# Two issue orders in a transformer block kernel: loads of cross attention, and the tile loop of the expert router

### What is the reference?

```python
# L0_ffn: every expert chooses its k = 512 best tokens out of 2048
scores = softmax(xt @ Wr, axis=-1)             # xt: (2048, 256), Wr: (256, 8)
G, idx = top_k(scores.T, k)
X_in = xt[idx]
...
# L1_xattn: 32 batches, 16 heads of 16, 64 queries, 256 keys
q = (query @ Wq.T + bq).reshape(B, T, H, D).transpose(0, 2, 1, 3)
k = (key @ Wk.T + bk).reshape(B, S, H, D).transpose(0, 2, 1, 3)
v = (value @ Wv.T + bv).reshape(B, S, H, D).transpose(0, 2, 1, 3)
scores = einsum('bhtd,bhsd->bhts', q, k) * scale + attn_mask[None, None]
scores = where(key_padding_mask[:, None, None, :], -inf, scores)
probs = softmax(scores, axis=-1)
out = einsum('bhts,bhsd->bhtd', probs, v).transpose(0, 2, 1, 3).reshape(B, T, E)
return out @ Wo.T + bo
```

### What does the change do?

In the cross attention, SyncE issues padding row and keys of batch n ahead of the values of batch n-2; waits and buffers are the same ones. In the router, all 16 normalised tiles get a place of their own (so the normalisation waits for nothing), transposes go through four PSUM banks and four SBUF buffers, with the logits of a tile two tiles behind its transposes; the logits of all tiles lie in one PSUM bank that VectorE copies once at the end. The loops are written out, and the normalised tiles are stored in four transfers of four tiles.

```diff
--- before.py
+++ after.py
@@ -1104,8 +1104,8 @@
         iota = s.sb("iota", [P, P])
         tok = s.sb("tok", [P, NT, 2])
         reset = s.sb("reset", [P, E, NT])
-        xn = s.sb("xn", [P, 2, D])
-        xT = s.sb("xT", [P, 2, DC, P])
+        xn = s.sb("xn", [P, NT, D])
+        xT = s.sb("xT", [P, 4, DC, P])
         lg = s.sb("lg", [P, NT, E])
         mx = s.sb("mx", [P, NT])
         pr = s.sb("pr", [P, E, NT])
@@ -1133,14 +1133,14 @@
         infoC = s.sb("infoC", [P, E, NT, SC, 5], BF16)
         hot = s.sb("hot", [P, 2, NT, P], BF16)
         part = s.sb("part", [P, 2, SC, 2])
-        ps_x = s.ps("ps_x", [P, 2, 512])
-        ps_l = s.ps("ps_l", [P, 2, 512])
-        ps_c = s.ps("ps_c", [P, 2, 512])
+        ps_x = s.ps("ps_x", [P, 4, 512])
+        ps_l = s.ps("ps_l", [P, 512])
+        ps_c = s.ps("ps_c", [P, 1, 512])
         ps_t = s.ps("ps_t", [P, 2, 512])
         names = ("w_in xn_ready xT_made xT_ready lg_made lg_used dve_step max_sub exped cnt_ready cnt_made "
                  "hot_ready tab_made tab_used scan_in scan_made").split()
         m = {n: s.sem(n) for n in names}
-        xn_out = [s.sem(f"xn_out{p}") for p in range(2)]
+        xn_out = s.sem("xn_out")
         x_out, w_in = s.sem("x_out"), s.sem("early_w_in")
         xi_in = [s.sem(f"xi_in{e}") for e in range(2)]
         NB = 30
@@ -1153,44 +1153,39 @@
             sp.dma_start(iota[:], a["rt_iota"].partition_broadcast(P)).then_inc(m["w_in"], 16)
             sp.dma_start(tok[:], a["rt_tok"]).then_inc(m["w_in"], 16)
             sp.dma_start(reset[:], a["rt_reset"].partition_broadcast(P)).then_inc(m["w_in"], 16)
-            with sp.Fori(0, NT // 2) as g:
-                for p in range(2):
-                    sp.wait_ge(m["xn_ready"], g * 2 + p + 1)
-                    sp.dma_start(xn_scr[g * 2 + p], xn[:, p]).then_inc(xn_out[p], 16)
+            for g in range(NT // 4):
+                sp.wait_ge(m["xn_ready"], g * 4 + 4)
+                sp.dma_start(xn_scr[g * 4:g * 4 + 4].rearrange("i p d -> p i d"), xn[:, g * 4:g * 4 + 4]).then_inc(xn_out, 16)
             sp.dma_start(out_scr.rearrange("(i p) d -> p i d", p=P), X[:]).then_inc(x_out, 16)
             for e in range(2):
                 expert_weights(sp, a, early, e, w_in)
                 sp.dma_start(early["b2"][:, e], a["L0_ffn_b2"][e].partition_broadcast(P)).then_inc(w_in, 16)
-            for p in range(2):
-                sp.wait_ge(xn_out[p], NT * 8 + 16)
+            sp.wait_ge(xn_out, NT * 4)
             sp.wait_ge(x_out, 16)
             sp.wait_ge(w_in, 128)
 
         @block.tensor
         def _(pe):
             pe.wait_ge(m["w_in"], 64)
-            def turn(i, p):
+            def turn(i):
                 pe.wait_ge(m["xn_ready"], i + 1)
+                if i >= 4:
+                    pe.wait_ge(m["xT_ready"], i - 3)
+                for c in range(DC):
+                    mm = nc.tensor.transpose(ps_x[:, i % 4, c * P:(c + 1) * P], xn[:, i, c * P:(c + 1) * P], ident)
+                mm.then_inc(m["xT_made"], 1)
+
+            def logits(i):
                 pe.wait_ge(m["xT_ready"], i + 1)
                 for c in range(DC):
-                    mm = nc.tensor.transpose(ps_x[:, p, c * P:(c + 1) * P], xn[:, p, c * P:(c + 1) * P], ident)
-                mm.then_inc(m["xT_made"], 1)
-
-            def logits(i, p):
-                pe.wait_ge(m["xT_ready"], i + 3)
-                pe.wait_ge(m["lg_used"], i + 1)
-                for c in range(DC):
-                    mm = nc.tensor.matmul(ps_l[:, p, 0:E], xT[:, p, c, :], wr[:, c, :], start=(c == 0), stop=(c == DC - 1))
+                    mm = nc.tensor.matmul(ps_l[:, i * E:(i + 1) * E], xT[:, i % 4, c, :], wr[:, c, :], start=(c == 0), stop=(c == DC - 1))
                 mm.then_inc(m["lg_made"], 1)
 
-            turn(0, 0)
-            with pe.Fori(0, NT // 2 - 1) as g:
-                for p in range(2):
-                    turn(g * 2 + p + 1, 1 - p)
-                    logits(g * 2 + p, p)
-            turn(NT - 1, 1)
-            logits(NT - 2, 0)
-            logits(NT - 1, 1)
+            for i in range(NT + 2):
+                if i < NT:
+                    turn(i)
+                if i >= 2:
+                    logits(i - 2)
             ones = consts[:, C_ONES]
             with pe.Fori(0, ROUNDS // 3) as g:
                 for r in range(3):
@@ -1213,42 +1208,24 @@
 
         @block.scalar
         def _(act):
-            act.sem_inc(m["xT_ready"], 2)
-            with act.Fori(0, NT // 2) as g:
-                for p in range(2):
-                    act.wait_ge(m["xT_made"], g * 2 + p + 1)
-                    nc.scalar.copy(xT[:, p], ps_x[:, p, 0:DC * P]).then_inc(m["xT_ready"], 1)
+            for i in range(NT):
+                act.wait_ge(m["xT_made"], i + 1)
+                if i >= 4:
+                    act.wait_ge(m["lg_made"], i - 3)
+                nc.scalar.copy(xT[:, i % 4], ps_x[:, i % 4, 0:DC * P]).then_inc(m["xT_ready"], 1)
             act.wait_ge(m["max_sub"], 1)
             nc.scalar.activation(lg[:], lg[:], ACT.Exp).then_inc(m["exped"], 1)
 
         @block.vector
         def _(dve):
-            dve.sem_inc(m["lg_used"], 2)
             dve.sem_inc(m["tab_used"], 2)
-            for p in range(2):
-                dve.sem_inc(xn_out[p], 16)
             dve.wait_ge(m["w_in"], 64)
-
-            def normalise(g, p):
-                i = g * 2 + p
-                dve.wait_ge(xn_out[p], g * 16 + 16)
-                dve.wait_ge(m["lg_used"], i + 1)
-                nc.vector.tensor_scalar(xn[:, p], X[:, i, :], mean_rstd[:, i, 0:1], mean_rstd[:, i, 1:2],
+            for i in range(NT):
+                nc.vector.tensor_scalar(xn[:, i], X[:, i, :], mean_rstd[:, i, 0:1], mean_rstd[:, i, 1:2],
                                         ALU.subtract, ALU.mult).then_inc(m["xn_ready"], 1)
-
-            def keep(i, p):
-                dve.wait_ge(m["lg_made"], i + 1)
-                nc.vector.tensor_scalar(lg[:, i, :], ps_l[:, p, 0:E], 1.0, None, ALU.mult).then_inc(m["lg_used"], 1)
-
-            normalise(0, 0)
-            with dve.Fori(0, NT // 2 - 1) as g:
-                for p in range(2):
-                    normalise(g + p, 1 - p)
-                    keep(g * 2 + p, p)
-            normalise(NT // 2 - 1, 1)
-            keep(NT - 2, 0)
-            keep(NT - 1, 1)
-            dve.wait_ge(m["lg_used"], NT + 2)
+            dve.wait_ge(m["lg_made"], NT)
+            nc.vector.tensor_copy(lg[:].rearrange("p i e -> p (i e)"), ps_l[:, 0:NT * E]).then_inc(m["lg_used"], 1)
+            dve.wait_ge(m["lg_used"], 1)
             step = Chain(dve, m["dve_step"])
 
             def do(ins):
@@ -1374,8 +1351,7 @@
         @block.gpsimd
         def _(pool):
             pool.sem_inc(m["tab_made"], 2)
-            for p in range(2):
-                pool.wait_ge(xn_out[p], NT * 8 + 16)
+            pool.wait_ge(xn_out, NT * 4)
             for e in range(2):
                 pool.wait_ge(m["tab_used"], e + 3)
                 for c in range(SC):
@@ -1641,7 +1617,7 @@
             sp.dma_start(bq[:], a["ca_bq"]).then_inc(m["w_in"], 16)
             for e in range(2):
                 sp.dma_start(am[e * S:(e + 1) * S], a["fside_SxS2_0"]).then_inc(m["w_in"], 16)
-            for n in range(NP):
+            def keys(n):
                 t, p = divmod(n, 2)
                 if t:
                     sp.wait_ge(m["pad_ready"], n - 1)
@@ -1649,15 +1625,24 @@
                 if t:
                     sp.wait_ge(m["s_made"], n - 1)
                 sp.dma_start(kT[:, p], kT_scr[t, p]).then_inc(kT_in[p], 16)
-                if n == 1:
-                    sp.dma_start(wo[:], a["L1_xattn_WoT"].rearrange("(c p) f -> p c f", p=P)).then_inc(m["wo_in"], 16)
-                    sp.dma_start(bv[:], a["ca_bv"]).then_inc(m["wo_in"], 16)
-                    sp.dma_start(sel[:], a["ca_sel"]).then_inc(m["wo_in"], 16)
-                    sp.dma_start(own[:], a["ca_own"]).then_inc(m["wo_in"], 16)
-                    sp.dma_start(bo[:], a["ca_bo"].partition_broadcast(P)).then_inc(m["wo_in"], 16)
+
+            def vals(n):
+                t, p = divmod(n, 2)
                 if t:
                     sp.wait_ge(m["pv_made"], n - 1)
                 sp.dma_start(v[:, p], v_scr[t, p]).then_inc(v_in[p], 16)
+
+            keys(0)
+            keys(1)
+            sp.dma_start(wo[:], a["L1_xattn_WoT"].rearrange("(c p) f -> p c f", p=P)).then_inc(m["wo_in"], 16)
+            sp.dma_start(bv[:], a["ca_bv"]).then_inc(m["wo_in"], 16)
+            sp.dma_start(sel[:], a["ca_sel"]).then_inc(m["wo_in"], 16)
+            sp.dma_start(own[:], a["ca_own"]).then_inc(m["wo_in"], 16)
+            sp.dma_start(bo[:], a["ca_bo"].partition_broadcast(P)).then_inc(m["wo_in"], 16)
+            for n in range(2, NP + 2):
+                if n < NP:
+                    keys(n)
+                vals(n - 2)
 
         @block.tensor
         def _(pe):
```

### What does the profiler show before the change?

The page is one execution under the profiler, slowest core; times in us unless marked ns, Lnnn a source line. Parts: engine busy times, 40 slices in busy tenths (PEclk is TensorE's granted clock), DMA queues, the critical chain, the costliest instruction groups (busy, mean ns, idle before and its releaser), DMA issues. The chain is left out here.

```text
span 2066.6 us, 34023 instructions
## 1 busy us (share of the span) xinstructions
PE 1496.8 (72%) x12979; PEld 1038.9 (50%) x12983; DVE 1065.7 (52%) x2303; ACT 640.4 (31%) x1316; POOL 395.9 (19%) x522
## 2 busy tenths in 40 slices
PE   5668989899467325999956777755899997495018
PEld 3335847657255313666634555644677675242003
DVE  4367577494832366111124666652455557545971
ACT  2243433434111100121115666542222222234441
POOL 0026134080400003233312333320000000001500
PEclk9868588796766555999977999877999999698559
DMA  9304013130220130244322222214100100000001
GB/s 314 131 11 122 34 41 124 32 102 33 41 83 22 41 130 20 64 128 128 74 51 74 69 66 66 62 33 145 24 21 20 41 21 21 0 0 0 0 0 41
DMA packets 127077, 125.60 MB, mean 61 GB/s; under 512 B 46417, under 2 KB 108257, under 8 KB 125922
## 3 DMA queue, kind: packets, MB, share of 16 engines
q1 hardware_dynamic: 100386, 91.28, 14.8%
q10 hardware_dynamic: 20416, 24.12, 3.4%
q0 software_dynamic: 6144, 8.39, 2.2%
HBM read 83.92 MB, written 31.46 MB: 56 GB/s over the span
## 5 line engine op out<-in xcount | busy, mean ns | idle before, releaser
L1776 ACT ACTIVATE ca_prob<-ca_lg,ca_mn 128x256 f32<-128x256 f32 x256 | 127.3, 499 | 83.7 <-DVE ca_mn L1888 83.7
L2427 POOL TENSOR_SCALAR ff_u<-ff_u 128x2048 f32<-128x2048 f32 x6 | 34.5, 5748 | 550.7 <-ACT ff_u L2400 550.7
L1888 DVE CUSTOM_DVE_ANT_0 ca_lg<-ca_ps,ca_amb 128x256 f32<-128x256 f32 x256 | 93.3, 416 | 67.7 <-PE ca_ps L1680 67.7
L1472 PE MATMUL ex_ps_h<-ex_xiT,moe_w 128*128 128x512 f32 x256 | 114.2, 605 | 1.3 <-DVE ex_xiT L1516 1.3
L1483 PE MATMUL ex_ps_y<-moe_w,ex_hT 128*128 128x256 f32 x512 | 112.4, 380 | 0.9 <-ACT ex_hT L1504 0.9
L1483 PEld LDWEIGHTS ex_ps_y<-moe_w,ex_hT 128*128 128x128 f32 x512 | 96.6, 190 | 15.8 <-issue 2.9
L1504 ACT ACTIVATE ex_hT<-ex_ps_h,moe_b 128x512 f32<-128x512 f32 x64 | 44.0, 687 | 176.2 <-PE ex_ps_h L1472 176.2
L1680 PE MATMUL ca_ps<-ca_kT,ca_qm 32*128 32x256 f32 x512 | 47.1, 490 | 63.4 <-issue 57.7
L2364 PE MATMUL ff_ps<-main_xnT,main_ffn_wT 128*128 x192 | 84.2, 601 | 6.1 <-DVE main_xnT L2464 6.1
L2031 PE MATMUL sa_ps<-sa_xu,sa_wq 128*128 128x256 f32 x256 | 63.9, 407 | 29.8 <-DVE sa_xu L2162 15.0
L2354 PE MATMUL ff_ps<-main_consts,ff_col 128*1 128x128 f32 x5 | 1.8, 351 | 115.1 <-DVE ff_col L2440 115.1
(11 more groups left out here) (355 smaller groups left out, 3388.7 us busy)
## 6 DMA issues: line engine op xcount, KB each, us to landing
moe_w<-in_L_ffn_W_dram SPq DMA_DIRECT2D x16, 1024.0 KB, 8.1
xa_ctxT<-in_ctxT_dram SPq DMA_DIRECT2D x32, 256.0 KB, 5.1
xa_ctxN<-in_ctx_dram SPq DMA_DIRECT2D x16, 512.0 KB, 6.3
kT_scr<-dn_kT ACTq DMA_DIRECT2D x16, 512.0 KB, 4.2
v_scr<-dn_v ACTq DMA_DIRECT2D x16, 512.0 KB, 4.9
ca_kT<-kT_scr SPq DMA_DIRECT2D x32, 256.0 KB, 3.5
ca_v<-v_scr SPq DMA_DIRECT2D x32, 256.0 KB, 2.6
sa_vs<-sa_v SPq DMA_DIRECT2D x16, 512.0 KB, 5.3
```

The source lines that it names most:

```text
L1472: mm = nc.tensor.matmul(ps_h[:, k % 4, :], w1[:, p, f, k * P:(k + 1) * P], xiT[:, p, f, :], start=(f == 0), stop=(f == DC - 1))
L1776: nc.scalar.activation(prob[:, n % 2, j], lg[:, n % 2, j], ACT.Exp, bias=mn[:, n % 2, j:j + 1], scale=-1.0, accum_out=sums[:, n // 2 % 2, ...
L1888: nc.vector.tensor_tensor_reduce(lg[:, n % 2, j], ps[:, j % 4, j // 4 * S2:(j // 4 + 1) * S2], amb[:, n % 2], 1.0, 3e38, ALU.add, ALU.min, ...
```

### How fast was the old version?

| what | value |
| --- | --- |
| time, median of 3 (lowest to highest) | 2064.82 us (2059.55 to 2069.77) |
| the profiled execution: its time, its span | 2068.42 us, 2066.6 us |
| busy PE, PE weight loads, DVE, ACT, POOL | 1496.8, 1038.9, 1065.7, 640.4, 395.9 us |
| granted TensorE clock, mean | 0.81 |
| 690 to 742 us (router's tiles and its start): PE busy, clock | 22.06 us, 0.50 |
| 1090 to 1150 us (cross attention begins): PE busy, clock | 42.58 us, 0.79 |
| 1150 to 1200 us: PE, ACT, DVE busy, clock | 39.06, 32.68, 32.53 us, 0.93 |
| 1200 to 1250 us: PE, ACT, DVE busy, clock | 37.83, 29.84, 29.13 us, 0.86 |
| 1250 to 1300 us: PE busy, clock | 38.91 us, 0.90 |
| 1300 to 1350 us: PE busy, clock | 37.91 us, 0.87 |
| 1350 to 1384 us (cross attention ends): PE busy, clock | 23.44 us, 0.85 |

### Faster or slower?

The kernel now needs 4.2% less time.

The kernel after takes 1978.35 us (median of 4, 1974.85 to 1979.81); the kernel before, run beside it, 2063.96 us. The ratio is 0.9581, with a 95% interval from 0.9554 to 0.9608: 85.6 us less. The profiled execution took 1974.85 us with a span of 1973.0 us, where before's had 2066.6 us, so the two traces lie 93.6 us apart, a little more than the medians. By the first and last starts of the stages in the two traces, 19.7 us of it lie in the router's tiles, 75.9 us between the first load of cross attention and the first product of self attention; the router's selection, the experts and the last stage are the same within 0.3 us, self attention is 2.9 us longer, and the router starts 1.3 us earlier.

A forecast was written before the change was run, and what follows sets the result against it. TensorE idling on the path that sets the end, behind late keys in cross attention and in the router's tiles, was taken as the bound: 2065 - 50 (cross attention) - 20 (router) = 1995 us, range 1970 to 2023 us.

The forecast's parts named there:

- the wait for the keys: Cross attention: scores stood behind 57.7 us of TensorE idle time; with keys issued about a batch earlier, this wait goes.
- the router's part: Router's 16 tiles: with nothing to wait for, bound by TensorE at about 1.35 us a tile, a gain of 20 us.
- That nearly the whole wait would be a gain, and no more than the wait: Cross attention: batches go at a mean of 6.7 us instead of 8.5, so nearly all the wait is gained, 50 us taken.
- The first kind: Cross attention after the change: even batches, with scales and queries on TensorE, go in 7.8 us.
- The second kind: Cross attention after the change: odd batches go in about 5.7 us.
- The way to the other side: Cross attention: denser TensorE gets the lower clock throughout, 86 us more, 2131 us; chance of slower 0.02.

### Why was the prediction right, and which of its terms was too small?

The forecast was 1995 us, faster with a chance of 0.94, in a range from 1970 to 2023 us; the time is 1978.35 us, from 2064. The direction, the wait for the keys and the router's part were right, and one term was mis-sized: cross attention was to give 50 us and gives 63.

**The main cause.** SyncE issued, for each batch, padding row, keys and values in one order, and the values waited for a value product that TensorE had just ended. So the next row and the next keys were issued only then, 4.61 us passed from the values' issue to the scores in the batch that was read (4.4 us in the median from 1100 to 1260 us), and TensorE stood idle for about 2 us of each batch, 57.7 us in the stage. With the new issue order alone and the old router the kernel took 1992.98 us, 0.9691 of before (0.9670 to 0.9712), 63 us less; from the first to the last scores it took 194 us where before had 268 us.

**That the keys' wait would go.** Right. In the kernel after, keys land some 8 us before they are needed, and the wait of 57.7 us is gone from TensorE's list. What the prediction did not see is that two transfers of SyncE are on that loop, not one. It named the keys and did not mention the padding row, although that row is issued between the values and the keys. With the keys put back behind the values and the rows left early, the kernel kept about half of the gain of the new order (2001.04 us, 0.9735 of before, where the new router alone has 0.9911 and all of the change 0.9581; 220 us of scores); with a useless second row put in front of those keys it was at 0.9959 and 259 us. With the keys early and the rows late it was at 0.9803, as VectorE and TensorE then waited for GpSimd, and GpSimd for the rows. The full gain needs both out of the way.

**That nearly the whole wait would be a gain, and no more than the wait.** This is the step that failed: its size. A batch was put at 8.5 us before and 6.7 us after, the mean of 7.8 us for the batches in which TensorE also multiplies scales and queries and of 5.7 us for those with the output projection. Measured are 6.13 and 6.34 us, a mean of 6.2: half a microsecond less, or about 14 us over 31 batches, which is about the 13 us that were missing. The first kind was priced too high. In the kernel before, such a batch had these transposes and value products:

```profile
1155.56 1.84 PE L1690 MATMUL ca_ps<-main_consts,ca_prob 128*128 128x128 f32 x8
1157.33 1.94 PE L1704 MATMUL ca_ps<-ca_pT,ca_v 128*32 128x128 f32 x32
```

The same work took 1.09 and 1.08 us one batch later, and with these two 7.8 us becomes 6.2, an estimate. The second kind was priced 0.6 us too low, as TensorE is not free of waits there; these are of the kernel after:

```profile
1152.53 0.66 PE L1675 MATMUL ca_ps<-main_consts,ca_prob 128*128 128x128 f32 x4 [0.49 <-DVE ca_pT L1880]
...
1155.53 1.09 PE L1675 MATMUL ca_ps<-main_consts,ca_prob 128*128 128x128 f32 x8 [0.16 <-ACT ca_pT L1768]
```

So the misses of the two kinds, 1.7 us too much and 0.6 us too little, cancel in part by luck. The missing term is TensorE's clock. Before, TensorE was busy 72 to 84% of the time and was granted 0.84 to 0.98, so it changed between its two levels of 1.2 and 2.4 GHz within each stretch; after, it is busy 94% and stays at 2.4 GHz. TensorE's busy time in the stage fell by 25.1 us with the same instructions. That the waits themselves held the clock down was shown by a kernel that kept the wait and filled it with 12 needless transposes a batch: the clock went to 1.00 and the time fell by 20 us, 0.9905 of before (0.9880 to 0.9930). So about a third of cross attention's 63 us can be had from the clock alone; by the interval it is 14 to 25 us. The page "TensorE: Matmul & The Clock Gate" of the Trainium skill, in its section on oscillation of the clock, tells of a kernel in which each wait for a transfer between bursts of work lets the next burst start at the lower clock. The trace of before agrees in part: the scores of a batch took 2.09 us behind these two waits, and 1.15 us behind one of 2.27 us at 1171.50 us.

```profile
1292.27 2.09 PE L1680 MATMUL ca_ps<-ca_kT,ca_qm 32*128 32x256 f32 x16 [2.10 <-issue]
...
1302.63 2.09 PE L1680 MATMUL ca_ps<-ca_kT,ca_qm 32*128 32x256 f32 x16 [2.56 <-issue]
```

**The way to the other side.** It was that denser work on TensorE would be granted the lower clock throughout, 2131 us. The reverse was measured: with TensorE busy 94% of the time, the clock was 1.00 in every stretch from 1100 to 1250 us.

**The router.** Right: 20 us forecast, 18 us measured with the new router alone (2036.8 us, 0.9911 of before), and 19.6 us between its first transpose and first maximum in the trace where 39.3 us had passed. The old pace of 2.46 and 2.74 us a tile was a chain from VectorE to TensorE and back: a tile was normalised only after the logits of the tile two before it were kept, and those stood on TensorE behind the transposes of the tile between; the new one, 1.17 us, is TensorE's own and somewhat less than the 1.35 us that was forecast, as the weight loads of one tile begin before those of the last have ended. The granted clock of these tiles stayed at 0.50, 1.2 GHz, although TensorE was busy 17.99 of 18.00 us. The two parts add: the product of their ratios is 0.9605, within the interval of the whole (0.9554 to 0.9608).

**How much a single trace says.** The unchanged cross attention took 268 us in the trace of before and 254 us in that of the kernel with only the router changed, at mean clocks of 0.89 and 0.92. A stage with short waits on TensorE varies with the clock it happens to get, so the 93.6 us between the traces are 8 us more than the 85.6 us between the medians.

### What carries over to other kernels?

A queue that issues several loads in one order, each behind its own wait, ties every load to the strictest wait ahead of it; go round such a loop and count every transfer in it, also the small one, since one row of 32 KB cost 46 us here over 30 batches. If TensorE's waits are what is removed, price the work behind them at the full clock too, and look at the granted clock of each stretch: waking the clock alone gave 20 of the 63 us here, while the router's tiles stayed at 0.50 without any wait. A filler of needless work in a wait is a cheap test of how much of a gain is the clock's.

### What did the runs show of the hardware?

A wait of about 2 us a batch on TensorE, never over 3.2 us for the scores, was enough to keep the mean granted clock near 0.89, and work of 1.5 us put into each of them brought it to 1.00. In the kernel with keys late and rows early TensorE waited 28.1 us for the scores in 30 waits, 0.9 us in the mean and 2.1 us at most, beside one of 3.2 us at the start, and the clock was 0.99. That TensorE is busy is not enough by itself: in the router's tiles of the kernel after it was busy 17.99 of 18.00 us at a clock of 0.50, and no run here shows why.

The landing of a load depends on its neighbour in the queue: the same 256 KB of keys took 2.6 us in the median from issue to landing when they went alone, 3.0 us right behind the values, and 3.4 us behind the values and a padding row. Behind a padding row alone, in the kernel after, it was 2.7 us. The page "DMA: Bandwidth & Descriptors" of the Trainium skill, in its section on the anatomy of a transfer, has a fit for transfers that GpSimd issues, of about 2 us and the bytes at 436 GB/s; for 256 KB that would be 2.6 us, an estimate by that page, and the loads that went alone, issued by SyncE, agree with it.

The lone keys, from the kernel with keys early and rows late (KB, us to landing):

```profile
ca_kT<-kT_scr SPq DMA_DIRECT2D x19, 256.0 KB, 2.6
```
